# A GNN layer on one core: unread matrix products in TensorE's pauses between two stages

### Which function is being tuned?

```python
def layer(x, src, dst, edge_attr, W1, b1, g1, be1, W2, b2):
    msg = relu(x[src] + edge_attr) + 1e-7
    m = segment_max(msg, dst)                    # finite, else 0
    e = exp(msg - m[dst])
    alpha = e / segment_sum(e, dst)[dst]
    agg = segment_sum(alpha * msg, dst)
    out = agg + x
    h = out @ W1.T + b1                          # 64 -> 128
    h = relu(layer_norm(h, g1, be1))             # eps 1e-5
    return h @ W2.T + b2                         # 128 -> 64

def reference(x, src, dst, edge_attr, ...):      # x, edge_attr: 50000 x 64, f32
    return layernorm(x + layer(...))             # dst is sorted
```

### What was edited?

A helper issues n matrix products of 128x512 fp32 elements (the identity times a tile of raw indices) into a PSUM bank whose contents nobody reads afterwards. One product is issued ahead of the last edge step's first products (after a wait for VectorE to have read the bank), one in the turn that finishes the last step, and one after the transposes of each of the last two steps; three after the merge and five more once the store of the middle rows has landed; and one after the first products with W1 of each of the first two node blocks. Nothing else is changed.

```diff
--- before.py
+++ after.py
@@ -885,6 +885,12 @@
         def _(pe):
             t = nc.tensor
 
+            def keep_clock(bank, n):
+
+
+                for _i in range(n):
+                    t.matmul(bank, ident[:, :], rawf[:, 0].rearrange("p g e -> p (g e)"), start=True, stop=True)
+
             pe.wait_ge(consts_made, 1)
             for a in range(3):
                 for g in range(4):
@@ -910,6 +916,11 @@
                     t.matmul(back_ps[:, 0, :], pick[:, 2, :], masks[:, bass.ds(q.j * GROUP, GROUP)],
                              start=True, stop=True).then_inc(partner_spread, 1)
                 s = slot.step(0)
+                if s and s.known and s.j == NI - 1:
+                    pe.wait_ge(weighed, NI - 1)
+                    keep_clock(msg_ps[:, NI % 2, :], 1)
+                if q and q.known and q.j == NI - 1:
+                    keep_clock(msg_ps[:, NI % 2, :], 1)
                 if s:
                     pe.wait_ge(maxed, s.j + 1)
                     if s.slot == 0:
@@ -936,6 +947,8 @@
                     for k in range(G):
                         ins = t.transpose(back_ps[:, 0, k * P:(k + 1) * P], hold[:, q.slot % 2, k * P:(k + 1) * P], ident[:, :])
                     ins.then_inc(turned_back, 1)
+                if q and q.known and q.j >= NI - 2:
+                    keep_clock(msg_ps[:, NI % 2, :], 1)
                 n = slot.step(1)
                 if n:
                     wait(pe, weighed, n.j - 1)
@@ -977,6 +990,9 @@
             pe.wait_ge(p_dve, BLOCKS_FOUND)
             t.matmul(mid_ps, mrg[:, 17:19], both_halves[:, :], start=True, stop=True).then_inc(m_pe, 1)
             pe.wait_ge(m_dve, MERGED)
+            keep_clock(y_ps, 3)
+            pe.wait_ge(mid_stored, 16)
+            keep_clock(y_ps, 5)
             pe.wait_ge(rows_made, NI)
             pe.wait_ge(a_made, NI)
             pe.wait_ge(weighed, NI)
@@ -1016,6 +1032,8 @@
                         ins = t.matmul(h_ps[:, s.slot % 2, half, :], w1_t[half * C:half * C + C, :],
                                        o_t[half * C:half * C + C, s.slot % 2, :], start=True, stop=True)
                     ins.then_inc(h_made, 1)
+                if s and s.known and s.j < 2:
+                    keep_clock(y_ps, 1)
 
             pipeline(pe, nodes, NB, R, 0, 3)
```

### Where does the old version spend its time?

The page is one execution under the profiler, slowest core; times in us unless marked ns, Lnnn a source line. Parts: engine busy times, 40 slices in busy tenths (PEclk is TensorE's granted clock), DMA queues, the critical chain, the costliest instruction groups (busy, mean ns, idle before and its releaser), DMA issues.

```text
span 829.7 us, 13686 instructions
## 1 busy us (share of the span) xinstructions
PE 663.4 (80%) x3359; PEld 394.6 (48%) x3359; DVE 714.4 (86%) x1262; ACT 657.0 (79%) x1227; POOL 568.5 (69%) x602
## 2 busy tenths in 40 slices
PE   1378778777787787767888874499999999999993
PEld 1245444554455444444444542255555555555552
DVE  4799999999999998898998978169889889889885
ACT  0578897798879777777777843289999999999993
POOL 7777777777777777777777770777777677777300
PEclk9999999999999989998888996599999999999995
DMA  6334455445444444444444335135455454555311
GB/s 103 55 85 108 104 122 121 101 103 125 116 103 101 104 109 111 113 110 101 104 103 102 88 77 178 47 92 151 133 153 147 135 148 142 129 145 143 94 51 48
DMA packets 143020, 91.45 MB, mean 110 GB/s; under 512 B 69668, under 2 KB 121078, under 8 KB 142986
## 3 DMA queue, kind: packets, MB, share of 16 engines
q1 hardware_dynamic: 117802, 64.53, 27.2%
q0 software_dynamic: 18816, 25.73, 16.1%
q10 hardware_dynamic: 6374, 0.90, 0.8%
HBM read 52.31 MB, written 38.79 MB: 110 GB/s over the span
## 4 chain that ended last, share of the span: by engine, by line
POOL 36%; PE 33%; issue 13%; DVE 4%; ACT 1%; DMA 1%; SPq 0%; POOLq 0%; DVEq 0%; ACTq 0%
POOL rows_in L519 34%; PE psum L1000 11%; PE psum L1008 10%; PE psum L1016 6%; PE psum L990 3%; PE psum L996 2%; POOL quot L535 2%; DVE state L729 1%; DVE hold L765 1%; DVE psum L752 0%; DMA rows_in<-in_x_dram,src_idx 0%; DVE state L797 0%; DVE hot_c L774 0%; DVE quot L745 0%; DMA quot<-seg_rows,pair_row 0%
## 5 line engine op out<-in xcount | busy, mean ns | idle before, releaser
L519 POOL DMA_INDIRECT rows_in<-in_x_dram,src_idx x368 | 348.2, 946 | 112.1 <-issue 111.5
L535 POOL DMA_INDIRECT quot<-seg_rows,pair_row x196 | 192.8, 984 | 88.5 <-issue 66.2
L1071 ACT ACTIVATE off_p<-node_ids,minus_p 128x128 bf16<-128x128 bf16 x392 | 119.2, 389 | 27.2 <-issue 27.2
L920 PE MATMUL psum<-state,ident 128*128 128x512 f32 x98 | 66.3, 764 | 60.4 <-DVE state L729 60.4
L1000 PE MATMUL psum<-w_t,same_bc 128*128 128x64 f32 x784 | 99.6, 281 | 0.0
L1000 PEld LDWEIGHTS psum<-w_t,same_bc 128*128 128x128 f32 x784 | 92.8, 194 | 11.3 <-issue 10.9
L1008 PE MATMUL psum<-state,mean_w 128*128 128x512 f32 x196 | 96.8, 616 | 1.6 <-ACT state L1116 1.6
L1064 ACT ACTIVATE psum<-psum 128x512 f32<-128x512 f32 x49 | 28.5, 582 | 67.6 <-PE psum L924 67.6
L729 DVE TENSOR_TENSOR_SCAN state<-same_bc,state,psum 128x512 f32<-128x512 f32 x49 | 62.2, 1270 | 22.9 <-PE psum L969 22.7
L774 DVE TENSOR_SCALAR hot_c<-col_ids,dst_c 128x196 bf16<-128x196 bf16 x392 | 76.0, 285 | 1.6 <-issue 1.4
L969 PE MATMUL psum<-ident,rows_in 128*128 128x128 f32 x392 | 59.6, 286 | 18.4 <-DMA rows_in<-in_x_dram,src_idx 18.4
(11 more groups left out here) (185 smaller groups left out, 1294.2 us busy)
## 6 DMA issues: line engine op xcount, KB each, us to landing
seg_rows<-row_out SPq DMA_DIRECT2D x98, 256.0 KB, 2.9
rows_in<-in_x_dram SPq DMA_DIRECT2D x48, 256.0 KB, 2.8
out_dram<-row_out SPq DMA_DIRECT2D x48, 256.0 KB, 2.1
rows_in<-in_edge_attr_dram SPq DMA_DIRECT2D x91, 128.0 KB, 2.5
rows_in<-in_x_dram,src_idx POOLq DMA_INDIRECT x368, 2.5
quot<-seg_rows,pair_row POOLq DMA_INDIRECT x196, 2.9
rows_in<-in_edge_attr_dram ACTq DMA_DIRECT2D x6, 128.0 KB, 4.1
rows_in<-in_x_dram,src_slot POOLq DMA_INDIRECT x24, 3.3
```

Source lines behind the costliest of these rows:

```text
L519: nc.gpsimd.indirect_dma_start(out=x_src[:, slot, k, half, :], out_offset=None, in_=x, in_offset=bass.IndirectOffsetOnAxis(ap=which, axis= ...
L535: nc.gpsimd.indirect_dma_start(out=agg[:, j % 4, 2 * q:2 * q + 2, :].rearrange("p k c -> p (k c)"), out_offset=None, in_=seg_rows[:, :], i ...
L920: t.matmul(drop_ps[:, s.slot % 2, :], ident[:, :], state[:, 0, late(s.slot)], start=True, stop=False, skip_group_check=True)
L1071: ins = a.activation(off_p[:, 2 * k + half, :], node_ids[:, :], ACT.Abs, bias=minus_p[:, bass.ds(h.j * G + k, 1), half])
```

### What were the times without the change?

| | before |
|---|---|
| median of 3 runs | 831.61 us (831.09 to 831.97) |
| profiled execution, own time | 831.9 us |
| its span | 829.7 us |
| TensorE matmul busy | 663.4 us (80%) |
| VectorE busy | 714.4 us (86%) |
| ScalarE busy | 657.0 us (79%) |
| GpSimd busy | 568.5 us (69%) |
| mean granted TensorE clock | 0.928 |

### What was expected?

The prediction took the chain to the store of the middle rows, then the pace of the node stage's gathers, as the bound. From 831.6 us it took some 0.9 off, giving 830.7 us, range 829.3 to 832.0.

### Faster or slower?

The kernel needs nearly the same time, 0.24% more.

| | before | after |
|---|---|---|
| median | 831.65 us (829.76 to 835.52, 22 runs) | 834.13 us (830.35 to 836.44, 22 runs) |
| ratio to before | | 1.0024, 95% interval 1.0013 to 1.0034 |
| span of the profiled execution | 829.7 us | 831.8 us |
| TensorE matmul busy | 663.4 us | 674.3 us |
| mean granted clock | 0.928 | 0.940 |

What follows compares the result with a forecast made beforehand.

Steps and rivals of the forecast that it cites:

- The gain at the end of the edge stage, at most 1.1 us: End of the edge stage: store of the middle rows, issued at 515.77, moves ahead by 1.1 us if the clock holds.
- 0.65 us of VectorE's wait: Last edge step: quicker product pairs into psum save no more than about 0.65 us, as VectorE idled only 0.63 us.
- 0.55 us of the last transposes: Last four transposes of hold, 1.12 us at the lower clock, save about 0.55 us at the full level.
- Faster products at the node stage's start only wait longer for the gathers: Node stage before 540 us: faster products gain nothing; the fourth block's sum waited 4.31 us for its gathers.
- Behind that the clock hardly counts: Behind the store of the middle rows: gathers set the pace; later TensorE is full at clock 1.00, same work.
- the added products lie in pauses, so they should cost nothing: All unread products: they run while TensorE pauses, so no time was charged for them.
- The strongest way to slower, 833 us: Node stage's start: longer pauses drop the clock just after 540 us, giving about 833 us; chance of slower 0.12.

### Why was the prediction wrong?

The prediction was 830.7 us (829.3 to 832.0), with 0.12 for slower; the change measured 834.13 us, 0.24% slower than before.

The main cause: the added products kept the clock up while the first two node blocks filled the pipeline, TensorE was done with them sooner, and it then paused 3.29 us instead of 1.39 for the third block. At the end of that pause the granted clock fell to 0.50, and it stayed there for about ten microseconds (540.2 to 550.4 us), nearly all of it on work that sets the end. The stretch from the fourth block's sum to the second block's products with W2 took 14.21 us instead of 10.18: 4.03 us lost in the profiled execution, against 1.50 us by which the middle rows' store came earlier. With the long pause filled by three more unread products the clock stayed at 1.00, the first block's products with W2 took 2.00 instead of 3.67 us, and the kernel took 830.73 us, against 832.6 us for the kernel before in the same series of runs, 0.24% faster.

Step by step:

- *The gain at the end of the edge stage, at most 1.1 us.* Right in mechanism and nearly in size; its two terms, 0.65 us of VectorE's wait and 0.55 us of the last transposes, add up to 1.2. From the last maximum scan to the store of the middle rows it is 13.64 us instead of 14.91: 1.27 us, of which 0.71 lie ahead of the scan that had waited and 0.56 behind it. VectorE's idle 0.63 us disappeared, as read from its row, and the last transposes went from 1.12 to 0.66 us. With only the four products of this part left in, the kernel took 830.47 us, against 832.6 us before in the same series, 0.26% faster (0.04 to 0.48%).
- *Faster products at the node stage's start only wait longer for the gathers.* Right: with the ten products of that part left out, the fourth block's sum came at 538.75 us, and with them at 538.77 us. They buy nothing, because the gathers set that time.
- *"Behind that the clock hardly counts" and "the added products lie in pauses, so they should cost nothing".* This is the step that failed. The prediction itself said that quicker products wait longer, and the trace of before showed the pause of 1.39 us, ahead of the third block's product with W1, that this waiting would lengthen; its sum stopped there, and took the clock behind the pause as given, because it was 1.00 between 540 and 550 us. That level was not a property of the stage. It came from the first blocks being slow: at the lower level their products (3.62 us for the first block's variance, 1.89 in the changed kernel) filled the time in which TensorE would have waited. The third block's release moved 1.50 us earlier (542.35 to 540.85), but the products ahead of it ended 3.40 us earlier (540.96 to 537.56), so the pause grew by 1.90 us.
- *The strongest way to slower, 833 us.* It named the right mechanism and place and was given too small a chance. It put the clock's fall just after 540 us, where it came (540.2 us). Its price, 2.3 us above the forecast, was too low as well: the stretch lost 4.03 us, since the clock stayed low for about ten microseconds, almost without a break in the work.

The Trainium skill, "TensorE: Matmul & The Clock Gate", section "HAM oscillation — how this bites in real kernels", tells of a kernel in which each burst of products starts at the lower clock because the wait ahead of it let the clock fall. The third block's rows here agree: 1.13 us for the product with W1 behind pauses of 1.39 and 1.46 us, 2.08 us behind pauses of 3.29 and 3.27 us.

The length of the pause alone does not decide it. With only the ten added products behind the edge stage left in, the first pair of the last edge step took 2.08 us behind a pause of 1.20 us, and the clock was 0.50 from 502 to 504 us; ahead of that pause there were only 0.49 and 0.38 us of products, behind another pause of 1.72 us.

What stays open: how often the clock falls there in runs that were not profiled. In the series of runs in which the three variants were timed, the kernel before ranged from 829.36 to 836.17 us, as wide as the change did in its own (830.35 to 836.44 us), and 12 of its 29 executions lay above 833 us, so it may lose its clock at times too; only its one profiled execution shows that it kept it. If so, the change makes a loss frequent that the kernel before already has at times.

### What carries over to other kernels?

A product that nobody reads can hold TensorE's clock through a pause, and it is worth that where the real products behind the pause are on the path to the end: four of them brought 1.27 us here in one profile, and 0.87 us in another, where the first of them did not hold it. Where another engine or the gathers set the pace, quicker products only move the waiting into one longer pause, and the question is which work comes behind it. Either fill that pause too, up to the stretch in which TensorE sets the end, or add no products in that part: the two ways took 830.73 and 830.47 us here, and the change, which filled only the pauses ahead of it, 834.13 us in another series of runs. The mean clock is no measure of such a change: it rose from 0.928 to 0.940 in the profile of a kernel that became slower.

### What did the hardware show beyond that?

- The clock was slow to come back. In the changed kernel TensorE was busy from 540.85 us on, every window full, and the granted clock was still 0.50 in the window from 549 to 550 us; with only the ten added products behind the edge stage left in it was back at 545.8 us, 3.3 us after the work began, behind a pause of nearly the same length. The Trainium skill, "TensorE: Matmul & The Clock Gate", section "What's actually happening", says that the number of slow products at a kernel's start differs from run to run of one kernel. The two times here, one profile each of two kernels, differ too; whether the spread of the change's times, 830.35 to 836.44 us, comes from this, no run here shows.
- The clock need not fall in the pause itself. Ahead of the third block it fell at 540.2 us, 0.7 us before the pause ended. Earlier in the changed kernel the unread products ended at 521.29 us and TensorE was idle for 3.37 us; the clock was still 1.00 until 526 us, and fell in the next microsecond, when TensorE was busy all the time.

```profile
525.00:526.00 1.00, 0.31 (x5) 0.07 (x3) 0.00 (x0) 0.60 (x1) 0.94 (x1) 1.00 0.26 66
526.00:527.00 1.00, 1.00 (x4) 0.28 (x4) 0.00 (x0) 0.00 (x0) 0.71 (x1) 0.75 0.26 66
527.00:528.00 1.00, 1.00 (x3) 0.49 (x2) 0.00 (x0) 0.38 (x1) 0.70 (x2) 0.50 0.14 37
```
